# A graph network on one core: a pick behind each tile addition in the last 26 merge turns

## The chip, the cores and the metric

The kernel runs on one core of a Trainium2 chip. The metric is the device time of one execution in microseconds (us), and the lower the better. TensorE (PE in the rows) does the matrix products, VectorE (DVE) the picks and the additions, ScalarE (ACT), GpSimd (POOL) and SyncE (SP) the rest and the transfers.

## The reference

There are 100,000 nodes with 32 features and 50,000 edges, sorted by their destination node. Two layers follow each other; h is a layer norm followed by a relu.

```python
h = jnp.maximum(_layernorm(x, axis=-1), 0.0)
x = x + _L0_gnn_ref(h, edge_index, edge_attr_32, W1, b1, W2, b2)   # edge network, segment_max over col
h = jnp.maximum(_layernorm(x, axis=-1), 0.0)
x = x + _L1_gnn_ref(h, src, dst)                                   # mean over the edges of a node
...
    msg_sum = jax.ops.segment_sum(h[src], dst, num_segments=n)
    deg = jax.ops.segment_sum(jnp.ones_like(dst, dtype=h.dtype), dst, num_segments=n)
    h_N = msg_sum / jnp.maximum(deg, 1.0)[:, None]
```

Only the last step matters here: the sum of edge values into node rows, which is added to x.

## The kernel before

**Tiling.** The edges are cut into C = 392 chunks of 128, eight (NB) to a group, in J = 49 groups. The nodes are cut into NT = 196 tiles of 512 (TILE), held in SBUF as 128 partitions of 4 rows of 32 numbers (`nodes`, TW = 128 columns a tile). Since the edges are sorted by destination, chunks and tiles can be merged as two sorted lists: a list of STEPS = 592 steps names for each step one chunk and one tile, so that every chunk meets every tile that it touches. The steps are done eight to a turn, in M = 74 turns, and each turn in two halves f = 0, 1 of four steps (HALF).

**One step.** VectorE writes a pick, a 128 x 512 matrix of zeros and ones that says which edge of the chunk goes to which node of the tile (`picks`, L694 to L699, the operation on L697). TensorE multiplies it with the chunk's values, which are split into three bf16 parts: 4 x 3 = 12 small products a step (`pair`, L1160), 48 a half, into PSUM bank f (`sum_ps[f]`). VectorE then adds the sums to the node tiles.

**Early and late turns.** In turns 0 to 47 the values of the edges are still being computed, a half's sums are gathered in one window and added by one operation (`add_window`, L872). Turn 48 (J - 1) is the first that TensorE does tile by tile (`tile_turn`). From there on, a half's four sums are added by four operations, one tile each (`add_tiles`, L874 to L879). The tile of a step is worked out on the engine's sequencer from a packed word that is loaded once a turn (`step_word`, L304), and two steps can have the same tile, so each addition waits on the semaphore `added` until the one in front of it has finished.

**Order of the late turns.** All engines run code whose order is written by hand. VectorE runs `sum_turn(i, add_tiles)` for i = 49 to 72 in a hardware loop (L943) and for i = 73 outside it. For each half f it waits for `sum_ready[f]` of turn i - 1, does the four additions of turn i - 1, then writes the four picks of turn i into `pick[:, f]`; the fourth pick raises `pick2_ready[f]`. Turn 73 has one half only, whose sums are added at the very end. TensorE runs `tile_turn` in a hardware loop too (L1201): for each half it waits for `added` (the bank is free, L1192) and `pick2_ready[f]`, does its 48 products and raises `sum_ready[f]`. So each half goes round between the two engines, and while one half is with VectorE the other is with TensorE. SyncE stores two groups of finished tiles a turn to HBM, when `added` is high enough (`store`, L485).

Of the kernel before, what the change touches and what calls it, by code (L numbers as in the profile page):

```python
# [9 lines left out]
ALU = mybir.AluOpType  # L10
# [7 lines left out]
NB = 8  # L18
# [4 lines left out]
HALF = 4  # L23
# [4 lines left out]
def used(eng, signal, count):  # L28

    if not (isinstance(count, int) and count == 0):  # L30
        eng.wait_ge(signal, count)

def gnn_kernel(nc, x, src, dst, edge_attr, W1, b1, W2, b2, out):
# [10 lines left out]
    J = -(-E // GE)  # L45
# [4 lines left out]
    NT = -(-N // TILE)  # L50
    LASTP = (N - (NT - 1) * TILE) // H4
    TG = HALF
    M = -(-(C + NT - 1) // NB)
# [8 lines left out]
    TW = H4 * D  # L62
# [4 lines left out]
    DONE = 2 * (J - 1)  # L67
# [12 lines left out]
    with ExitStack() as ctx:  # L80
        def sb(name, shape, dt=F32):
            return ctx.enter_context(nc.sbuf_tensor(name, shape, dt))

        def sem(name):
            return ctx.enter_context(nc.semaphore(name))

        def sems(name, n=SLOTS):
            return [sem(f"{name}{u}") for u in range(n)]

        nodes = sb("nodes", [P, (NT + HALF - 1) * TW])
        edges = sb("edges", [P, C * 3 * D // 2])
        node_of = sb("node_of", [P, TILE], F16)
        rel = sb("rel", [P, STEPS])
# [3 lines left out]
        pick = sb("pick", [P, 2, HALF, TILE], BF16)  # L98
# [122 lines left out]
        sum_ps = [banks[f] for f in range(2)]  # L221
# [43 lines left out]
        pick2_ready, sum_ready, added = sems("pick2_ready"), sems("sum_ready"), sem("added")  # L265
# [5 lines left out]
        def cols(v, at, n):  # L271
            return v[:, at:at + n] if isinstance(at, int) else v[:, bass.ds(at, n)]
# [28 lines left out]
        def step_word(eng, i):  # L301

            row = steps[0:1, i:i + 1] if isinstance(i, int) else steps[0:1, bass.ds(i, 1)]
            _, v = nc.values_load_multi_w_load_instructions(  # L304
                row, engines=(eng.engine,), min_val=0, max_val=(1 << FIELD + (NB - 1) * BITS) - 1,
                skip_runtime_bounds_check_because="the word was packed from these fields")
            return v[0]
# [4 lines left out]
        def chunk_of(word, n):  # L312
            first = word & ((1 << FIELD) - 1)
            return (first + more_of(word, n) if n else first).with_bounds(min_val=0, max_val=C - 1)

        def tile_of(word, i, n, top=NT - 1):
            return (i * NB + n - chunk_of(word, n)).with_bounds(min_val=0, max_val=top)
# [240 lines left out]
        def _(dve):  # L558
# [56 lines left out]
            for w, v in enumerate((a_b, t_b)):  # L615
                for ps, o, n in at_ps[w]:
                    n = min(n, STEPS - o)
                    ins = dve.tensor_copy(v[:, o:o + n], ps[:, 0:n])
            link(ins)
            for k in range(NB):  # L620
                ins = dve.tensor_scalar(hot[:, k, :], a_b[0:J, :], float(k), j8[0:J, :], ALU.subtract, ALU.is_equal)
# [6 lines left out]
            for n in range(1, NB):  # L628
                ins = dve.tensor_scalar(step_bits[:, :, n], step_bits[:, :, n], FIELD + (n - 1) * BITS, None,
                                        ALU.logical_shift_left)  # L630
# [8 lines left out]
            for q in range(4):  # L639
                v = same_prev[:, q * GE // 4:(q + 1) * GE // 4]  # L640
                ins = dve.tensor_tensor_scan(prefix[:, q * GE // 4:(q + 1) * GE // 4], v, v, 1.0, ALU.mult, ALU.mult)
# [15 lines left out]
            for table, done in ((rel_last, rel_last_sum), (rel[:, :], rel_sum)):  # L657
                dve.wait_ge(done, 1)
                for n in range(2):
                    part = slice(n * STEPS // 2, (n + 1) * STEPS // 2)  # L660
                    ins = dve.scalar_tensor_tensor(table[:, part], t_b[:, part], -float(TILE), rel_ps[n],
                                                   ALU.mult, ALU.add)
# [4 lines left out]
            for w in range(4):  # L667
                ins = dve.tensor_copy(line[:, w, :], line_ps[w])
# [5 lines left out]
            for w in range(2):  # L674
                ins = dve.tensor_copy(from_rows[0:J, w:w + 1], rows_ps[w])
# [16 lines left out]
            dve.memset(scr[:, 0:8 * P], 0.0).then_inc(weights_zero, 1)  # L692
            dve.wait_ge(table_ready, 1)

            def picks(i, f, table, done):
                for q in range(HALF):
                    ins = dve.tensor_scalar(pick[:, f, q, :], node_of[:, :], cols(table, i * NB + (f * HALF + q), 1),  # L697
                                            None, ALU.is_equal)
                ins.then_inc(done[f], 1)  # L699

            def table_turn(i):
                for f in range(2):
                    used(dve, t_sum[f], i)
                    picks(i, f, rel_last, pick_ready)
# [17 lines left out]
            for h in range(H4):  # L722
                ins = dve.tensor_scalar(none[:, h, :], th_ps[h], 0.0, pcol[:, 1:2], ALU.is_equal, ALU.mult)
            link(ins)
            for h in range(H4):
                ins = dve.scalar_tensor_tensor(by_h[:, h, :], th_ps[h], -1.0, none[:, h, :], ALU.add, ALU.add)
# [141 lines left out]
            def add_window(t, f, word):  # L868
                dve.wait_ge(sum_ready[f], t + 1)
                used(dve, added, t * 2 + f)  # L870
                v = cols(nodes, tile_of(word, t, f * HALF) * TW, HALF * TW)
                dve.tensor_tensor(v, v, sum_ps[f][:, :], ALU.add).then_inc(added, 1)  # L872

            def add_tiles(t, f, word):  # L874
                dve.wait_ge(sum_ready[f], t + 1)
                for q in range(HALF):
                    dve.wait_ge(added, (t - (J - 1)) * NB + (DONE + f * HALF + q))
                    v = cols(nodes, tile_of(word, t, f * HALF + q, NT) * TW, TW)
                    dve.tensor_tensor(v, v, sum_ps[f][:, q * TW:(q + 1) * TW], ALU.add).then_inc(added, 1)  # L879

            def sum_turn(i, add=add_window, halves=2):
                word = None if isinstance(i, int) and i == 0 else step_word(dve, i - 1)
                for f in range(2):
                    if word is not None:
                        add(i - 1, f, word)
                    if f < halves:
                        picks(i, f, rel, pick2_ready)
                    yield

            def third_part(j):  # L890
                into = cols(parts, j * (NB * 3 * D), NB * 3 * D).rearrange("p (k w d) -> p k w d", w=3, d=D)
                dve.wait_ge(hi_ready, j + 1)
                dve.tensor_tensor(rest, val, into[:, :, 0], ALU.subtract).then_inc(rest_ready, 1)
                yield
                dve.wait_ge(mid_ready, j + 1)
                dve.tensor_tensor(into[:, :, 2], rest, into[:, :, 1], ALU.subtract).then_inc(parts_ready, 1)
# [44 lines left out]
            for _ in sum_turn(J - 1):  # L941
                pass
            with dve.Fori(J, M - 1) as i:  # L943
                for _ in sum_turn(i, add_tiles):
                    pass
            for _ in sum_turn(M - 1, add_tiles, halves=1):
                pass
            add_tiles(M - 1, 0, step_word(dve, M - 1))

        @block.scalar  # L950
        def _(act):
# [272 lines left out]
```

## Time and profile before

| | us |
|---|---|
| median of 3 runs | 1754.4 (1751.89 to 1754.47) |
| the profiled execution, its own time | 1756.74 |
| its span in the profile | 1754.9 |
| first addition of one tile to the last one | 1572.08 to 1751.33 |

The profile follows one execution by the hardware profiler. Busy times and waits are given by engine and line of the program. A busy TensorE is modelled from its pipelined products.
### The profile page before, as it was taken

To read this page: it belongs to the slowest core of one execution; us is meant where nothing else is said; L and a number is where in the kernel's file an instruction comes from. 1 tells how busy PE (TensorE), PEld (TensorE's weight loads), DVE (VectorE), ACT (ScalarE), POOL (GpSimd) and SP (SyncE) were. 2 spreads that over 40 slices of the span, in tenths; PEclk is the share of its full clock that TensorE was granted. 3 is DMA by queue.
4 is the path that set the end of the run, shared out by engine and by line. 5 is a ranking of instruction groups with operands and counts; after the bars stand their busy time and mean duration, and the time that the engine had idled before them with its cause. 6 is when DMAs were issued, how large, how long until landed. Compare 5 with 4: busy or idle time off the path is not lost.

```text
span 1754.9 us, 35406 instructions
## 1 busy us (share of the span) xinstructions
PE 1002.0 (57%) x8654; PEld 680.5 (39%) x8655; DVE 1221.2 (70%) x3317; ACT 264.8 (15%) x639; POOL 1158.3 (66%) x1188
## 2 busy tenths in 40 slices
PE   4688881000233345655665553777777767777776
PEld 2333330000222234444444432555555555556665
DVE  8599997889733357767766755667776777666665
ACT  0000004542211112222222211111111111110000
POOL 7777777777777777777777737777777777730000
PEclk9999996555555566667766765555555555555555
DMA  4263005763233346666666656222222222202222
GB/s 51 65 180 89 13 13 134 208 169 90 35 69 71 67 86 119 118 109 118 116 114 117 112 95 138 49 58 49 49 49 58 49 49 49 58 16 70 74 72 77
DMA packets 471757, 145.68 MB, mean 83 GB/s; under 512 B 312665, under 2 KB 471483, under 8 KB 471728
## 3 DMA queue, kind: packets, MB, share of 16 engines
q1 hardware_dynamic: 399818, 111.69, 27.4%
q0 software_dynamic: 37632, 19.54, 8.6%
q10 hardware_dynamic: 34278, 14.16, 3.0%
q14 instruction: 22, 0.18, 0.0%
q8 instruction: 7, 0.11, 0.0%
HBM read 82.74 MB, written 62.53 MB: 83 GB/s over the span
## 4 chain that ended last, share of the span: by engine, by line
POOL 64%; issue 23%; DVE 5%; DVEq 3%; PE 3%; DMA 1%; ACT 0%; POOLq 0%; SPq 0%; ACTq 0%
POOL edges L513 22%; POOL xs L513 21%; POOL nodes L513 20%; DVE nodes L879 3%; DVEq L879 2%; DVE pick L697 2%; PE bank L1145 1%; PE bank L1160 1%; DMA edges<-in_dst 1%; PE bank L1149 0%; DVEq L697 0%; DMA nodes<-x_and_last_edge,idx 0%; DMA xs<-running_max,idx 0%; ACT nodes L1041 0%; DVE nodes L800 0%
## 5 line engine op out<-in xcount | busy, mean ns | idle before, releaser
L1160 PE MATMUL bank<-edges,pick 128*128 x7056 | 440.0, 194 | 169.8 <-DVE pick L697 75.9
L513 POOL DMA_INDIRECT xs<-running_max,idx x392 | 385.7, 984 | 142.9 <-issue 119.2
L513 POOL DMA_INDIRECT edges<-in_x,edges x392 | 391.2, 998 | 125.6 <-issue 122.5
L1160 PEld LDWEIGHTS bank<-edges,pick 128*128 128x128 bf16 x7056 | 365.7, 106 | 277.6 <-issue 243.1
L513 POOL DMA_INDIRECT nodes<-x_and_last_edge,idx x392 | 379.5, 968 | 124.7 <-issue 124.7
L1145 PE MATMUL bank<-nodes,scr 128*128 128x256 f32 x588 | 246.7, 604 | 321.5 <-DVE nodes L800 321.5
L1145 PEld LDWEIGHTS bank<-nodes,scr 128*128 128x128 f32 x588 | 180.8, 317 | 386.3 <-issue 191.7
L697 DVE TENSOR_SCALAR pick<-node_of,edges 128x512 bf16<-128x512 f16 x592 | 175.3, 360 | 12.8 <-PE bank L1117 2.6
L1117 PE MATMUL bank<-pick,edges 128*128 128x512 bf16 x592 | 154.4, 384 | 37.3 <-DVE pick L697 37.0
L697 DVE TENSOR_SCALAR pick<-node_of,rel 128x512 bf16<-128x512 f16 x588 | 175.7, 360 | 0.0
L1149 PE MATMUL bank<-nodes,scr 128*128 128x256 f32 x196 | 66.7, 471 | 136.1 <-ACT nodes L1041 136.1
L778 DVE TENSOR_REDUCE st<-nodes 128x8 f32 (+1 forms) x49 | 20.5, 419 | 156.6 <-DMA nodes<-x_and_last_edge,idx 156.6
L906 DVE TENSOR_TENSOR scr<-xs,scr 128x256 f32<-128x256 f32 x49 | 21.1, 430 | 144.0 <-DMA xs<-running_max,idx 144.0
L879 DVE TENSOR_TENSOR nodes<-nodes,bank 128x128 f32 x204 | 58.6, 287 | 73.2 <-DVE nodes L879 60.2
L1117 PEld LDWEIGHTS bank<-pick,edges 128*128 (+1 forms) x592 | 56.1, 97 | 134.0 <-issue 90.5
L1149 PEld LDWEIGHTS bank<-nodes,scr 128*128 128x128 f32 x196 | 38.8, 220 | 165.0 <-ACT nodes L1041 161.0
L1173 PE MATMUL bank<-zeros 1*128 1x512 bf16 x96 | 57.6, 600 | 46.9 <-DVE nodes L872 31.6
L872 DVE TENSOR_TENSOR nodes<-nodes,bank 128x512 f32 x96 | 65.5, 682 | 11.8 <-issue 5.7
L1033 ACT ACTIVATE nodes<-nodes 128x8 int32 (+1 forms) x49 | 10.5, 215 | 317.7 <-DMA nodes<-x_and_last_edge,idx 317.7
L813 DVE SCALAR_TENSOR_TENSOR carry<-carry,nodes 32x1 f32<-32x1 f32 x196 | 41.7, 213 | 11.5 <-DVE carry L813 0.3
L1044 ACT ACTIVATE nodes<-bank,b_sb 128x256 f32<-128x256 f32 x49 | 35.3, 720 | 73.0 <-PE bank L1149 73.0
L977 ACT ACT_TABLE_LOAD x1 | 1.3, 1283 | 275.9 <-DVE edges L739 275.9
(147 smaller groups left out, 1074.8 us busy)
## 6 DMA issues: line engine op xcount, KB each, us to landing
x_h_gain_of_edge<-nodes SPq DMA_DIRECT2D x147, 128.0 KB, 3.3
scr<-x_h_gain_of_edge SPq DMA_DIRECT2D x49, 384.0 KB
x_and_last_edge<-scr ACTq DMA_DIRECT2D x48, 264.0 KB, 3.0
nodes<-segment_masks SPq DMA_DIRECT2D x98, 128.0 KB
nodes<-in_x SPq DMA_DIRECT2D x48, 256.0 KB
out<-nodes SPq DMA_DIRECT2D x48, 256.0 KB
x_plus_h<-nodes SPq DMA_DIRECT2D x39, 256.0 KB, 3.0
nodes<-x_plus_h SPq DMA_DIRECT2D x39, 256.0 KB, 5.9
```

Source lines behind the costliest of these rows:

```text
L513: pool.indirect_dma_start(rows(k), None, table, bass.IndirectOffsetOnAxis(ap=index[:, c:c + 1], axis=0)).then_inc(landed, 16)
L697: ins = dve.tensor_scalar(pick[:, f, q, :], node_of[:, :], cols(table, i * NB + (f * HALF + q), 1), None, ALU.is_equal)
L813: dve.scalar_tensor_tensor(to, carry[lanes, u:u + 1], pens[u][lanes, 1, EW - 1:EW], local[lanes, EW - 1:EW], ALU.add, ALU.max).then_inc(ca ...
L872: dve.tensor_tensor(v, v, sum_ps[f][:, :], ALU.add).then_inc(added, 1)
L879: dve.tensor_tensor(v, v, sum_ps[f][:, q * TW:(q + 1) * TW], ALU.add).then_inc(added, 1)
L906: dve.tensor_tensor(best, rows2[r], pk[u][:, :, 1], ALU.max).then_inc(best_ready, 1)
L1044: act.activation(msg.rearrange("p (i k) -> p k i", k=NB), msg_ps.rearrange("p (k i) -> p k i", k=NB), ACT.Identity, bias=b2_sb[:, 0:1]).th ...
L1117: ins = pe.matmul(t_ps[b][:, :], cols(mark, i * NB + (n - b * P), P), pick[:, f, q, :], start=begin and n == 0, stop=end and n == NB - 1)
L1145: ins = pe.matmul(hid_ps[:, w * EW:(w + 1) * EW], w1_sb[:, o, w, :], v, start=o == 0, stop=o == 2)
L1149: ins = pe.matmul(msg_ps, w2_sb[:, w, :], hid[:, w * EW:(w + 1) * EW], start=w == 0, stop=w == 1)
L1160: ins = pe.matmul(into[:, h * D:(h + 1) * D], pick[:, f, q, h * P:(h + 1) * P], rows[:, w * D:(w + 1) * D], start=start and w == 0, stop=w ...
L1173: pe.matmul(sum_ps[f][:, :].rearrange("p (q n) -> p q n", n=P), zeros[:, :], zeros[:, :].unsqueeze(1).to_broadcast([1, HALF * TW // P, P]) ...
```

## The change

The helper `picks` gets two arguments: a function that is called ahead of each pick, and whether picks are made at all. `add_tiles` becomes `add_tile`, the addition of one tile, with the wait on `sum_ready` ahead of a half's first. The late turns have a function of their own, `late_turn`, which gives the addition of tile q as the function ahead of pick q. So in each half of turns 49 to 72, and in the first half of turn 73, VectorE does addition, pick, addition, pick and so on, instead of four additions and then four picks. What each operation reads, writes, waits for and raises is the same. TensorE's and SyncE's code is the same.

```diff
-            def picks(i, f, table, done):
+            def picks(i, f, table, done, before_each=lambda q: None, more=True):
                 for q in range(HALF):
-                    ins = dve.tensor_scalar(pick[:, f, q, :], node_of[:, :], cols(table, i * NB + (f * HALF + q), 1),
-                                            None, ALU.is_equal)
-                ins.then_inc(done[f], 1)
+                    before_each(q)
+                    if more:
+                        ins = dve.tensor_scalar(pick[:, f, q, :], node_of[:, :],
+                                                cols(table, i * NB + (f * HALF + q), 1), None, ALU.is_equal)
+                if more:
+                    ins.then_inc(done[f], 1)
...
-            def add_tiles(t, f, word):
-                dve.wait_ge(sum_ready[f], t + 1)
-                for q in range(HALF):
-                    dve.wait_ge(added, (t - (J - 1)) * NB + (DONE + f * HALF + q))
-                    v = cols(nodes, tile_of(word, t, f * HALF + q, NT) * TW, TW)
-                    dve.tensor_tensor(v, v, sum_ps[f][:, q * TW:(q + 1) * TW], ALU.add).then_inc(added, 1)
+            def add_tile(t, f, q, word):
+                if q == 0:
+                    dve.wait_ge(sum_ready[f], t + 1)
+                dve.wait_ge(added, (t - (J - 1)) * NB + (DONE + f * HALF + q))
+                v = cols(nodes, tile_of(word, t, f * HALF + q, NT) * TW, TW)
+                dve.tensor_tensor(v, v, sum_ps[f][:, q * TW:(q + 1) * TW], ALU.add).then_inc(added, 1)
...
+            def late_turn(i, halves=2):
+                word = step_word(dve, i - 1)
+                for f in range(2):
+                    picks(i, f, rel, pick2_ready, lambda q: add_tile(i - 1, f, q, word), f < halves)
...
             with dve.Fori(J, M - 1) as i:
-                for _ in sum_turn(i, add_tiles):
-                    pass
-            for _ in sum_turn(M - 1, add_tiles, halves=1):
-                pass
-            add_tiles(M - 1, 0, step_word(dve, M - 1))
+                late_turn(i)
+            late_turn(M - 1, halves=1)
+            word = step_word(dve, M - 1)
+            for q in range(HALF):
+                add_tile(M - 1, 0, q, word)
```

What stands on VectorE in the loop of the late turns, from the first half's first addition (TENSOR_TENSOR) to its second, before (REGISTER_ALU and ISA are register operations of the sequencer):

```order
L879 TENSOR_TENSOR nodes<-nodes,bank0 128x128
L877 REGISTER_ALU
L879 ISA [waits added]
L879 REGISTER_ALU
L879 ISA
L879 TENSOR_TENSOR nodes<-nodes,bank0 128x128
```

The same place in the changed kernel, whose lines are numbered anew (L882 is the addition, L699 the pick):

```order
L882 TENSOR_TENSOR nodes<-nodes,bank0 128x128
L699 ISA
L699 TENSOR_SCALAR pick<-node_of,rel 128x512
L880 REGISTER_ALU
L882 ISA [waits added]
L882 REGISTER_ALU
L882 ISA
L882 TENSOR_TENSOR nodes<-nodes,bank0 128x128
```

A pick with its register operation now stands between the addition and the wait of the next. At the end of the loop's body the row before was:

```order
L697 TENSOR_SCALAR pick<-node_of,rel 128x512
L697 ISA
L697 TENSOR_SCALAR pick<-node_of,rel 128x512
L943 REGISTER_ALU
L943 COMPARE_AND_BRANCH
```

and in the changed kernel it is:

```order
L882 ISA
L882 TENSOR_TENSOR nodes<-nodes,bank1 128x128
L699 ISA
L699 TENSOR_SCALAR pick<-node_of,rel 128x512
L950 REGISTER_ALU
L950 COMPARE_AND_BRANCH
```

One pick is left between the last addition and the branch, where there were four.

## Rows read from the trace of the kernel before

**Rows 1.** The page: the span, and the chain that ended last, by engine.
```profile
span 1754.9 us, 35406 instructions
...
POOL 64%; issue 23%; DVE 5%; DVEq 3%; PE 3%; DMA 1%; ACT 0%; POOLq 0%; SPq 0%; ACTq 0%
```

**Rows 2.** Windows (stretch, then length, busy of PE, PEld, DVE, ACT, POOL, PEclk, DMA, GB/s).
```profile
1572.08:1742.25 170.17, 123.02 (x2302) 105.67 (x2299) 103.58 (x385) 0.00 (x0) 0.00 (x0) 0.50 0.23 68
...
1568.93:1574.23 5.30, 5.21 (x96) 4.42 (x96) 2.54 (x9) 0.00 (x0) 0.00 (x0) 0.50 0.01 3
```

**Rows 3.** Waits from 1575 to 1742 us (total us, times, longest).
```profile
DVE nodes L879 <- DVE nodes L879: 54.8, 141, 0.8
...
PE bank L1160 <- DVE nodes L879: 24.1, 24, 1.4
PE bank L1160 <- DVE pick L697: 22.5, 23, 1.2
```

**Rows 4.** Timeline of one late turn (start, length, engine, line, operation, [idle before]).
```profile
1600.82 2.56 PE L1160 MATMUL bank<-edges,pick 128*128 x48 [0.93 <-DVE pick L697]
1600.83 0.29 DVE L879 TENSOR_TENSOR nodes<-nodes,bank 128x128 f32 x1 [0.46 <-issue]
...
1602.81 0.29 DVE L879 TENSOR_TENSOR nodes<-nodes,bank 128x128 f32 x1 [0.36 <-DVE nodes L879]
1603.01 1.14 DVE L697 TENSOR_SCALAR pick<-node_of,rel 128x512 bf16<-128x512 f16 x4
1604.06 0.28 DVE L879 TENSOR_TENSOR nodes<-nodes,bank 128x128 f32 x1
...
1604.38 2.60 PE L1160 MATMUL bank<-edges,pick 128*128 x48 [1.01 <-DVE nodes L879]
1604.83 0.29 DVE L879 TENSOR_TENSOR nodes<-nodes,bank 128x128 f32 x1 [0.49 <-DVE nodes L879]
...
1606.33 1.13 DVE L697 TENSOR_SCALAR pick<-node_of,rel 128x512 bf16<-128x512 f16 x4
...
1607.91 2.55 PE L1160 MATMUL bank<-edges,pick 128*128 x48 [0.93 <-DVE pick L697]
1607.92 0.29 DVE L879 TENSOR_TENSOR nodes<-nodes,bank 128x128 f32 x1 [0.45 <-issue]
```

**Rows 5.** Pieces of the chain of waits in another turn (start, length, what).
```profile
1649.29 0.06 DVEq L943
...
1650.44 0.30 DVE nodes L879
1650.77 0.09 DVEq L879
...
1651.11 0.30 DVE nodes L879
...
1652.42 0.09 DVE nodes L879
...
1652.58 0.07 DVEq L697
...
1653.14 0.09 DVEq L879
```

**Rows 6.** Timeline of turn 48 on TensorE.
```profile
1568.93 5.30 PE L1160 MATMUL bank<-edges,pick 128*128 x96 [0.69 <-issue]
```

**Rows 7.** TensorE's sequencer by line: the branch at 1652.7 us and the next wait.
```profile
L1201 PEldq COMPARE_BRANCH  x1: 215/215/215, 1652.7 to 1652.7; - x1
...
L1192 PEldq ALU_OP  x1: 36/36/36, 1653.6 to 1653.6; - x1
```

**Rows 8.** Waits of SyncE from 1560 us on.
```profile
SPq L485 <- DVE nodes L879: 167.5, 24, 42.5
```

**Rows 9.** Timeline of the end.
```profile
1746.23 2.53 PE L1160 MATMUL bank<-edges,pick 128*128 x48 [1.07 <-DVE nodes L879]
...
1751.33 0.29 DVE L879 TENSOR_TENSOR nodes<-nodes,bank 128x128 f32 x1 [0.47 <-DVE nodes L879]
```

More of the change, by code:

```diff
@@ L872, in add_window, with sum_turn @@
                 dve.tensor_tensor(v, v, sum_ps[f][:, :], ALU.add).then_inc(added, 1)
-            def add_tiles(t, f, word):
-                dve.wait_ge(sum_ready[f], t + 1)
-                for q in range(HALF):
-                    dve.wait_ge(added, (t - (J - 1)) * NB + (DONE + f * HALF + q))
-                    v = cols(nodes, tile_of(word, t, f * HALF + q, NT) * TW, TW)
-                    dve.tensor_tensor(v, v, sum_ps[f][:, q * TW:(q + 1) * TW], ALU.add).then_inc(added, 1)
-            def sum_turn(i, add=add_window, halves=2):
+            def add_tile(t, f, q, word):
[4 more added lines that the diff above has]
+                dve.tensor_tensor(v, v, sum_ps[f][:, q * TW:(q + 1) * TW], ALU.add).then_inc(added, 1)
+            def sum_turn(i):
                 word = None if isinstance(i, int) and i == 0 else step_word(dve, i - 1)
@@ L884, in sum_turn @@
                     if word is not None:
-                        add(i - 1, f, word)
-                    if f < halves:
-                        picks(i, f, rel, pick2_ready)
+                        add_window(i - 1, f, word)
+                    picks(i, f, rel, pick2_ready)
                     yield
+            def late_turn(i, halves=2):
+                word = step_word(dve, i - 1)
+                for f in range(2):
+                    picks(i, f, rel, pick2_ready, lambda q: add_tile(i - 1, f, q, word), f < halves)
             def third_part(j):
```

## The prediction

> **What bounds the kernel now.** I start with the page [rows 1]. Over the whole span GpSimd's gathers hold 64% of the chain that ended last, so most of the kernel is out of this change's reach. The change touches only what comes after: from the first addition of a single tile at 1572.08 us to the last at 1751.33 us [rows 9], 179 of 1754.9 us. The windows view of that stretch [rows 2] shows no work on ScalarE and GpSimd, and neither TensorE (123.0 of 170.2 us) nor VectorE (103.6 of 170.2 us) full. It holds 24 turns, from the first addition of the loop's first turn to the first addition of turn 73, so a turn takes 170.17 / 24 = 7.09 us.
>
> Who waits for whom is in the waits view [rows 3]. VectorE waits 54.8 us for its own additions, 141 times, and not once for TensorE. TensorE waits 46.6 us for VectorE, 47 times, which is once a half. So VectorE sets the pace, and the pace is not its work but the gap between two additions: each waits until the one in front of it has finished, and then works out its tile. The timeline of a turn shows it [rows 4]: additions of 0.29 us with 0.36 to 0.49 us idle ahead of each, then four picks in 1.14 us with nothing between them.
>
> **The step from one addition to the next.** The pieces of the chain [rows 5] give it: an addition starts at 1650.44, the sequencer gets past the wait at 1650.77, and the next addition starts at 1651.11. That is 0.33 us until the wait opens and 0.34 us of register operations behind it, 0.67 us in all; the steps of the turn in [rows 4] (1600.83 to 1602.81) are 0.66 us each. Between additions VectorE's datapath is free from about 0.20 us after the start of one (the first pick starts there, 1602.81 to 1603.01) to 0.66 us.
>
> **What the change takes away.** A pick occupies 0.26 us: four take 1.14 us and the addition behind them starts 1.05 us after the first pick's start [rows 4], 1.05 / 4. It fits into the free 0.46 us. The pick's own register operation also stands ahead of the wait, and the sequencer has time for it: the operation for the following pick starts 0.16 us after an addition's start (1652.42 to 1652.58, [rows 5]), and the wait opens at 0.33 us. I take the step with a pick in it as 0.66 us, unchanged. Bounds: the pick can cost nothing, or all of its 0.26 us, if the wait is only looked at when the pick is through; I take nothing, because in [rows 5] the sequencer passes an addition's wait at 1653.14 while the four picks that began at about 1652.62 still run (the same picks in [rows 4] last 1.14 us). Both ends stay for the range.
>
> **VectorE's turn.** Seven steps of 0.66 us are 4.62 us. The eighth goes through the branch: it starts at 1649.29, and the next turn's first addition at 1650.44, so 1.15 us [rows 5]. In the new order one pick instead of four stands ahead of it: 0.16 us to the operation behind the pick's and one register operation of about 0.08 us more, so the branch comes 0.24 us after the last addition. 0.24 + 1.15 = 1.39 us. Together 6.01 us, where the old turn was 7.09 us.
>
> **TensorE's turn is next in line.** Two halves without any wait take 5.30 us: turn 48, whose picks lay ready [rows 6]. Then the loop's branch. The half that starts with the addition at 1650.44 [rows 5], as the one at 1600.82 does with that at 1600.83, takes 2.56 us [rows 4] and ends at 1653.00; the branch is taken up at 1652.7, its sequencer stands at the next wait at 1653.6 [rows 7], and from there I estimate 0.3 us to the first product: the wait on the picks is one register operation behind, and in [rows 4] a product starts 0.23 us after the picks have ended (1604.15 to 1604.38). So the gap between the last product and the first of the next turn is at least 1653.86 - 1653.00 = 0.86 us, and TensorE's turn 5.30 + 0.86 = 6.16 us. I take TensorE to bound the new turn, narrowly.
>
> **The round trip of a half** is a third bound. VectorE's visit: three steps (1.98 us), 0.20 us to the last pick's start and 0.35 us for it (1.14 less three times 0.26), 2.53 us. TensorE starts 0.23 us later for one half, 0.45 us for the other (1606.33 + 1.13 to 1607.91), and takes 2.56 us; then VectorE's first addition follows after 0.3 us (at the end [rows 9] the products stop at 1748.76, and three steps of 0.29 + 0.47 us ahead of 1751.33 is 1749.05) to 0.45 us. That is 5.6 to 6.0 us, below 6.16.
>
> **The sum.** A turn goes from 7.09 to 6.16 us, 0.93 us less, and 24 of them give 22.3 us. In turn 73 four picks come out of the way, which is 4 x 0.26 less what the additions outside the loop make longer, about 0.8 us. The end is as before: 2.53 us of products, four additions alone, the last store. Total 23.1 us. Everything ahead of turn 49 keeps its operations and order: 0. SyncE costs nothing: it waits for VectorE for 167.5 us there [rows 8], and and its two stores a turn take 0.23 of the DMA engines' time over the stretch [rows 2], which becomes 0.23 x 7.09 / 6.16 = 0.26. What is late next is TensorE's branch, its load of the step's word and its 96 products. The profiled execution, 1756.7 us by its own time, would become 1733.6 us; it stands 2.3 us above the median of the runs, so from the median 1754.4 I get **1731.3 us**.
>
> **The rivals.** *A, faster still: VectorE or the round trip sets the turn, 6.0 us.* TensorE's busy share rises from 0.72 to about 0.84, and if its clock went from 1.2 to 2.4 GHz, or if its branch hid more than I read from two rows, TensorE would not be the bound. Then 24 x 1.08 + 0.8 = 26.7 us, 1727.7 us. Against the clock: in turn 48 TensorE is busy 5.21 of 5.30 us at a granted 0.50 [rows 2]. The Trainium skill (TensorE: Matmul & The Clock Gate, "Part 1: The HAM clock gate") says that the slow clock is the default and that activity releases it. By that rule the denser turns could be granted the fast clock; the rows so far don't bear it out. Chance 0.10.
>
> *B, the slow step.* The second addition of the second half comes 0.77 us after the first (1604.06 to 1604.83), 0.11 us more than the others, and that first one had started straight behind a pick. If an addition so near to a pick always passes on 0.11 us, the steps are 0.77 us and VectorE's turn 8 x 0.11 = 0.88 us longer than 6.01: 6.89 us. Gain 24 x 0.20 + 0.8 = 5.6 us, 1748.8 us. Against: the new picks end 0.1 us ahead of the next addition. It may as well be the place in the code, once a turn, and then 6.01 + 0.11 = 6.12 us is still hidden by TensorE's 6.16. Chance 0.10.
>
> *C, slower: the gap can't be filled.* If the wait between two additions is looked at only when the pick is through, or if the gap is the engine's own draining, each pick adds its whole 0.26 us to a step: 0.92 us. Then a turn is 7 x 0.92 + 1.39 + 0.26 = 8.09 us, 1.00 us more than now, and the time 1754.4 + 24 = 1778 us. It decides from a step of 0.81 us on: (7.09 - 1.39) / 7. A step near that gives no change, 1754 us. For it: 54.8 us of waits [rows 3] whose inside no row shows. Against: a pick starts 0.20 us after an addition that lasts 0.29 us [rows 4], and picks follow each other every 0.26 us though one lasts 0.35 us, so operations overlap and no draining stands between them. The Trainium skill speaks for C: VectorE: DVE Perf Modes, "The DRAIN you can't avoid", says that after each operation the next does not start until the pipeline is empty, and that leaving out semaphores gains nothing. By it the sum would be +24 us; by the rows it is -23.1 us. I go by the rows. Chance 0.05, and 0.03 for about no change.
>
> *D, the change doesn't do what it says.* The order of the instructions shows the pick between addition and wait in all halves, so I give this nothing.
>
> **How the numbers follow.** My forecast has 0.72: its turn lies between 6.1 us and 6.55 us (both engines and the round trip are within 0.2 us of each other, so each can make the other late), which is 1730 to 1741 us. With A the range 1725 to 1742 us holds 0.82; B, C and no change are left out. A measurement here can tell about 0.2% (3.5 us) from no change. Forecast, A and B are faster by more: 0.92. No change 0.03, C 0.05.
>
> **What would show it.** Right: additions about 0.66 to 0.77 us apart with one pick in each gap; the 141 waits of an addition for an addition mostly gone or short; TensorE's idle time once a turn, near 0.9 us and ended by "issue", not by a pick; VectorE waiting for `sum_ready`, some 0.1 to 0.2 us a turn; a turn of 6.16 us. Wrong: steps of 0.8 us or more (C), TensorE still idle 0.9 us twice a turn behind the picks (B), a granted clock above 0.50 (A), or a turn whose two halves differ because one of the waits moved.

## The result

| | before | changed |
|---|---|---|
| median of 4 runs, us | 1754.43 | 1728.62 |
| lowest to highest, us | 1751.89 to 1758.40 | 1727.35 to 1729.75 |
| span of the profiled execution, us | 1754.9 | 1726.7 |
| start of the first to start of the last addition of one tile, us | 1572.08 to 1751.33: 179.25 | 1566.93 to 1723.07: 156.14 |
| one late turn, us | 7.09 | 6.16 |

The ratio of the runs is 0.9851 (95% interval 0.9831 to 0.9870), 25.8 us between the medians. Of the two traces, the late turns save 179.25 - 156.14 = 23.1 us; the rest of the difference in span lies ahead of them, where the program is the same.

The windows view of the changed kernel, over the same 24 turns as in [rows 2]:

```profile
1566.93:1714.75 147.82, 123.27 (x2304) 106.24 (x2301) 106.03 (x385) 0.00 (x0) 0.00 (x0) 0.50 0.27 78
```

147.82 / 24 = 6.16 us a turn. TensorE's busy time is that of before (123.3 and 123.0 us) in 22.4 us less. VectorE's is 2.4 us more (106.0 instead of 103.6 us): a pick by itself takes 0.35 us, where four in a row took 1.14 us. The granted clock is still 0.50, and the DMA share went from 0.23 to 0.27. Its waits from 1575 to 1712 us, beside [rows 3]:

```profile
PE bank L1167 <- DVE nodes L882: 20.1, 23, 0.9
DVE nodes L882 <- PE bank L1167: 18.3, 22, 0.8
DVE nodes L882 <- issue: 7.0, 35, 0.2
```

The 141 idle stretches between two additions are gone: each addition still waits for the one in front of it, but a pick runs meanwhile. TensorE is put down as waiting once a turn instead of twice, and VectorE once a turn. The timeline of one turn tells what these are (L1167 is TensorE's product, as L1160 was in [rows 4]):

```profile
1646.87 2.57 PE L1167 MATMUL bank<-edges,pick 128*128 x48 [0.17 <-issue]
1647.24 0.29 DVE L882 TENSOR_TENSOR nodes<-nodes,bank 128x128 f32 x1 [0.83 <-PE bank L1167]
1647.44 0.35 DVE L699 TENSOR_SCALAR pick<-node_of,rel 128x512 bf16<-128x512 f16 x1
1647.91 0.29 DVE L882 TENSOR_TENSOR nodes<-nodes,bank 128x128 f32 x1
...
1649.23 0.29 DVE L882 TENSOR_TENSOR nodes<-nodes,bank 128x128 f32 x1
...
1649.90 0.29 DVE L882 TENSOR_TENSOR nodes<-nodes,bank 128x128 f32 x1
...
1650.33 5.28 PE L1167 MATMUL bank<-edges,pick 128*128 x96 [0.89 <-DVE nodes L882]
1650.67 0.29 DVE L882 TENSOR_TENSOR nodes<-nodes,bank 128x128 f32 x1 [0.22 <-issue]
...
1651.98 0.29 DVE L882 TENSOR_TENSOR nodes<-nodes,bank 128x128 f32 x1
...
1653.37 0.29 DVE L882 TENSOR_TENSOR nodes<-nodes,bank 128x128 f32 x1 [0.83 <-PE bank L1167]
```

An addition starts at 1647.24, its pick 0.20 us later, the next addition at 1647.91: the step is 0.67 us with a pick in it, where it was 0.67 us without one. The first step of the second half (1649.90 to 1650.67) is 0.77 us, as before (1604.06 to 1604.83 in [rows 4]). TensorE's 96 products of a turn now run with 0.1 to 0.2 us between the halves and 0.89 us at the loop's branch. That pause of 0.89 us is put down to an addition that had been over for 0.1 us; it is nearly the 0.86 us that the branch alone was reckoned to take. VectorE's 0.83 us ahead of 1653.37 are put down to TensorE, but they are the branch of VectorE's own loop: the step across it is 1.39 us (1651.98 to 1653.37), and it stays between 1.38 and 1.40 us in the run `short_after` below, where a third of TensorE's late products is left out.

The end, beside [rows 9]: 2.53 us of products and then additions alone, as it was.

```profile
1717.94 2.53 PE L1167 MATMUL bank<-edges,pick 128*128 x48 [0.84 <-DVE pick L699]
...
1723.07 0.29 DVE L882 TENSOR_TENSOR nodes<-nodes,bank 128x128 f32 x1 [0.47 <-DVE nodes L882]
```

### The profile page after: what moved, and what is told of

Its sections match the earlier page's. It is cut to its first block, busy times and chain, and to the rows that moved or that the text cites. A ratio compares the mean times of both kernels' runs of the same rounds, so it can differ in the third digit from the quotient of the medians.

```text
span 1726.7 us, 35390 instructions
## 1 busy us (share of the span) xinstructions
PE 997.3 (58%) x8638; PEld 678.6 (39%) x8655; DVE 1226.7 (71%) x3317; ACT 265.2 (15%) x639; POOL 1151.8 (67%) x1188
## 4 chain that ended last, share of the span: by engine, by line
POOL 64%; issue 23%; PE 4%; DVE 4%; DVEq 2%; DMA 1%; ACT 0%; POOLq 0%; SPq 0%; ACTq 0%
POOL edges L513 22%; POOL xs L513 22%; POOL nodes L513 20%; PE bank L1167 2%; DVE pick L699 2%; DVEq L882 2%; PE bank L1152 2%; DVE nodes L882 1%; DMA edges<-in_dst 1%; PE bank L1156 0%; DVEq L880 0%; DVEq L304 0%; ACT nodes L1048 0%; DMA nodes<-x_and_last_edge,idx 0%; DMA xs<-running_max,idx 0%
## 5 line engine op out<-in xcount | busy, mean ns | idle before, releaser
L1167 PE MATMUL bank<-edges,pick 128*128 x7056 | 439.9, 194 | 146.0 <-issue 69.4
L513 POOL DMA_INDIRECT xs<-running_max,idx x392 | 381.7, 974 | 142.9 <-issue 119.2
L1167 PEld LDWEIGHTS bank<-edges,pick 128*128 128x128 bf16 x7056 | 367.1, 107 | 252.3 <-issue 219.1
L1152 PEld LDWEIGHTS bank<-nodes,scr 128*128 128x128 f32 x588 | 176.2, 309 | 387.9 <-issue 194.2
L699 DVE TENSOR_SCALAR pick<-node_of,rel 128x512 bf16<-128x512 f16 x588 | 189.5, 363 | 0.0
L699 DVE TENSOR_SCALAR pick<-node_of,edges 128x512 bf16<-128x512 f16 x592 | 175.6, 361 | 13.5 <-PE bank L1124 3.2
L1156 PEld LDWEIGHTS bank<-nodes,scr 128*128 128x128 f32 x196 | 39.1, 222 | 164.5 <-ACT nodes L1048 160.4
L882 DVE TENSOR_TENSOR nodes<-nodes,bank 128x128 f32 x204 | 58.7, 288 | 47.5 <-PE bank L1167 21.1
```

What stands on the lines that cost most here:

```text
L513: pool.indirect_dma_start(rows(k), None, table, bass.IndirectOffsetOnAxis(ap=index[:, c:c + 1], axis=0)).then_inc(landed, 16)
L1152: ins = pe.matmul(hid_ps[:, w * EW:(w + 1) * EW], w1_sb[:, o, w, :], v, start=o == 0, stop=o == 2)
L1156: ins = pe.matmul(msg_ps, w2_sb[:, w, :], hid[:, w * EW:(w + 1) * EW], start=w == 0, stop=w == 1)
L1167: ins = pe.matmul(into[:, h * D:(h + 1) * D], pick[:, f, q, h * P:(h + 1) * P], rows[:, w * D:(w + 1) * D], start=start and w == 0, stop=w ...
```

## The experiments

Each run was profiled, and the turn is read in the same way in all: it is the stretch from the loop's first addition of one tile to the first addition of turn 73, divided by 24. A step is the time from the start of one addition to the start of the next. Ratios are against runs of the kernel before on the same chip. The windows rows below start and end at these two additions.

### control and again: where the other microseconds come from

`control` is the kernel before and `again` the changed one, both without an edit.

> The kernel before, unchanged. It shows how far two executions of one program differ ahead of the late turns: my theory of the 2.7 us by which the change gained more than the 23.1 us predicted is that they come from the part ahead of the late turns, which the change doesn't touch, and are chance from run to run. Expected: ratio 1.000 within 0.2%, a late stretch (first to last addition of one tile) of 179.2 us within 0.3 us, while its start moves by some us between profiles. Rival: the late stretch itself varies by 2 us or more.

> The changed kernel, once more. By the theory above the late stretch is 156.1 us within 0.3 us again (a turn of 6.16 us), and the gain in the runs lies between 22 and 27 us. Rival (the change also makes something ahead of the late turns faster, by the place of the code): the first addition of one tile comes 5 us earlier than in the kernel before again, in every profile, and the gain stays near 26 us.

`control`: ratio 0.9999 (0.9986 to 1.0011), 12 runs from 1747.78 to 1755.63 us. `again`: ratio 0.9873 (0.9853 to 0.9893), which is 22.3 us of 1752.19; between the medians it is 21.4 us.

```profile
1570.40:1740.53 170.13, 123.00 (x2302) 105.72 (x2299) 103.54 (x384) 0.00 (x0) 0.00 (x0) 0.50 0.23 68
```
```profile
1569.03:1716.80 147.77, 123.21 (x2304) 105.89 (x2301) 105.92 (x384) 0.00 (x0) 0.00 (x0) 0.50 0.27 78
```

The late turns repeat within 0.05 us (170.17 and 170.13, 147.82 and 147.77), while their start moves: 1572.08 and 1570.40 us for the old program, 1566.93 and 1569.03 for the changed one, and from 1563.72 to 1573.18 in the other experiments, whose earlier part is the same. So the gain of the change is the 23.1 us of the late turns, and what the medians show more or less (25.8 and 21.4 us) fits the spread of the part ahead.

### first_half and second_half: one half each

```diff
 for f in range(2):
-    picks(i, f, rel, pick2_ready, lambda q: add_tile(i - 1, f, q, word), f < halves)
+    if f == 0:                      # second_half: f == 1
+        picks(i, f, rel, pick2_ready, lambda q: add_tile(i - 1, f, q, word), f < halves)
+    else:
+        for q in range(HALF):
+            add_tile(i - 1, f, q, word)
+        if f < halves:
+            picks(i, f, rel, pick2_ready)
```

> Only the first half of each late turn has a pick behind each addition; the second half has four additions and then four picks, as before. VectorE's own turn: 4 steps of 0.66 and 3 of 0.66 to 0.77 and 1.79 through the branch, 6.4 to 6.5 us. Round trip of the second half: 3.28 us visit, 0.45 to TensorE, 2.56 of products, 0.43 back, 6.7 us. By my theory (three bounds, the longest decides) a turn is 6.7 us, a gain of 24 x 0.39 = 9 us. Rival (VectorE's idle time alone counts): 6.45 us, a gain of 15 us.

> Only the second half of each late turn is interleaved. VectorE's own turn: 3 steps of 0.66, 1.26 past the four picks, 0.77, 2 of 0.65 and 1.39 through the branch, 6.7 us; the round trip of the first half is 3.32 + 0.23 + 2.56 + 0.42 = 6.5 us. By my theory a turn is 6.7 us, a gain of 9 to 10 us, and the two gains of one half each (9 and 9) add up to less than the 23 of both. Rival (each half gives its share): 9 + 14 = 23.

```profile
1567.50:1732.70 165.20, 123.07 (x2302) 105.68 (x2299) 105.81 (x384) 0.00 (x0) 0.00 (x0) 0.50 0.24 70
```
```profile
1563.72:1724.40 160.68, 123.17 (x2304) 105.88 (x2301) 103.60 (x385) 0.00 (x0) 0.00 (x0) 0.50 0.25 72
```

`first_half`: 165.20 / 24 = 6.88 us a turn, ratio 0.9971 (0.9956 to 0.9987). It is 0.2 us above my 6.7 and far from the rival's 6.45. VectorE waits for TensorE here: the step from the first half's last addition to the second half's first is 1.03 to 1.10 us in turns 50 to 72, where it is 0.66 us without a wait. The size was off because I took the second half's visit as 3.28 us; with its long first step it is 0.77 + 0.65 + 0.65 + 0.20 + 1.14 = 3.41 us, and 3.41 + 0.45 + 2.56 + 0.47 = 6.89 us. `second_half`: 160.68 / 24 = 6.70 us, as expected, ratio 0.9940 (0.9921 to 0.9958); here no step is longer than VectorE's own. The turns give back 0.21 and 0.39 us where both together give 0.93: the half that isn't interleaved holds the turn, in `first_half` by the round trip and in `second_half` by VectorE's own turn. That the gains of the two are not shares of one sum is what tells the three bounds from a mere count of idle time.

### two_picks: how much room the gap has

```diff
                         ins = dve.tensor_scalar(pick[:, f, q, :], node_of[:, :],
                                                 cols(table, i * NB + (f * HALF + q), 1), None, ALU.is_equal)
+                        if spare:
+                            extra = scr[:, (f * HALF + q) * EW:(f * HALF + q + 1) * EW].bitcast(BF16)
+                            ins = dve.tensor_scalar(extra, node_of[:, :],
+                                                    cols(table, i * NB + (f * HALF + q), 1), None, ALU.is_equal)
...
-                    picks(i, f, rel, pick2_ready, lambda q: add_tile(i - 1, f, q, word), f < halves)
+                    picks(i, f, rel, pick2_ready, lambda q: add_tile(i - 1, f, q, word), f < halves, True)
```

> The changed kernel with one more operation behind each pick of the late turns: the same pick once more, into unused memory (it doubles the picks and leaves nothing out). My theory: VectorE is free from 0.20 to 0.66 us in each step, a pick takes 0.26 of it, so a second one overruns the gap by 0.06 us only: steps of 0.72 to 0.73 us, VectorE's turn 6.11 + 8 x 0.06 = 6.6 us and the round trip of the second half 6.11 + 0.26 + 3 x 0.06 = 6.55 us, so a turn of 6.6 us, 24 x 0.44 = 10.6 us slower than the changed kernel. Rival (the gap is no free time, the picks' cost went down in another way, or the wait is looked at only behind the picks): each step grows by 0.26 us or more, a turn of 8.2 us, 50 us slower than the changed kernel.

```profile
1640.09 0.28 DVE L886 TENSOR_TENSOR nodes<-nodes,bank 128x128 f32 x1
1640.29 0.34 DVE L699 TENSOR_SCALAR pick<-node_of,rel 128x512 bf16<-128x512 f16 x1
1640.55 0.34 DVE L703 TENSOR_SCALAR scr<-node_of,rel 128x512 bf16<-128x512 f16 x1
1640.82 0.28 DVE L886 TENSOR_TENSOR nodes<-nodes,bank 128x128 f32 x1
```

In this timeline of `two_picks` the step is 0.73 us with two picks in it. The turn is 156.48 / 24 = 6.52 us (from 1573.18 to 1729.66), 0.36 us more than the changed kernel's (0.44 expected), for 8 more picks of 0.26 us: 2.1 us of work cost 0.36 us. The rival's 8.2 us, by which every step would grow by 0.26 us, did not come. The ratio is 0.9933 (0.9910 to 0.9955), still faster than before. The gap is free time, up to about 0.46 us of it.

### short_after: TensorE's products made fewer

```diff
-                    for w in range(3):
+                    for w in range(2 if start else 3):
...
-                                        stop=w == 2 and (start or (stop and h == H4 - 1)))
+                                        stop=w == (1 if start else 2) and (start or (stop and h == H4 - 1)))
```

It leaves out the third part of the edge values in the late turns, 16 of 48 products a half. It ran once, in 1729.08 us, so only its trace is used.

> The changed kernel with two of the three products of each pick and row block in the late turns: it leaves out the third part of the edge values there, 16 of 48 products a half. TensorE's half goes from 2.56 to about 1.8 us. My theory (TensorE's 6.16 us bounds the turn, VectorE's own 6.11 us is right behind it): a turn of 6.11 us, only 0.05 us less, and VectorE's step between the halves 0.66 instead of 0.71 us. Rival (something that includes TensorE's products, the round trip, holds both): a turn of 5.4 to 5.6 us.

```profile
1568.75:1715.22 146.47, 90.59 (x1536) 70.64 (x1536) 105.84 (x385) 0.00 (x0) 0.00 (x0) 0.50 0.27 79
```
```profile
PE bank L1167 <- DVE pick L699: 51.1, 44, 1.3
DVE nodes L882 <- issue: 24.0, 45, 0.9
```

146.47 / 24 = 6.10 us: with a third of TensorE's late work gone the turn falls by 0.06 us only, to the 6.11 us expected. Now TensorE waits twice a turn for picks (the first of these rows, 1.2 us each), and VectorE for nothing but its own sequencer. So 6.10 us is VectorE's own turn, right under the 6.16 us.

### pick_first and unroll_pe: TensorE's side

`pick_first` puts each pick of the late turns ahead of its addition; `unroll_pe` takes two turns of TensorE's late loop at a time.

```diff
                 for q in range(HALF):
-                    before_each(q)
+                    if not pick_ahead:
+                        before_each(q)
                     if more:
+                        if pick_ahead and q == 0:
+                            dve.wait_ge(sum_ready[f], i)
                         ins = dve.tensor_scalar(pick[:, f, q, :], node_of[:, :],
                                                 cols(table, i * NB + (f * HALF + q), 1), None, ALU.is_equal)
-                if more:
+                        if pick_ahead and q == HALF - 1:
+                            ins.then_inc(done[f], 1)
+                    if pick_ahead:
+                        before_each(q)
+                if more and not pick_ahead:
                     ins.then_inc(done[f], 1)
```
```diff
-            with pe.Fori(J, M - 1) as i:
-                tile_turn(i)
+            with pe.Fori(0, (M - 1 - J) // 2) as n:
+                tile_turn(n * 2 + J)
+                tile_turn(n * 2 + (J + 1))
```

> Each pick of the late turns stands ahead of its addition instead of behind it. VectorE's visit to a half then ends with an addition, and TensorE's release comes about 0.26 us earlier; the branch comes one register operation earlier too, VectorE's turn 5.98 us, the round trip 5.85 us. My theory (TensorE's own 6.16 us bounds): a turn of 6.16 us, the time of the changed kernel within 1 us. Rival (the round trip of the second half bounds the changed kernel): a turn of 6.0 us or less, 4 us faster. It also tells where the step of 0.77 us comes from: if from the place in the code, it goes or stands elsewhere; if from the half, it stays the fifth.

> The changed kernel with TensorE's loop of the late turns over two turns at a time, so that every second branch (0.37 us by TensorE's sequencer) goes. TensorE's own turn is then 5.98 us in the mean. My theory: VectorE's 6.11 us bounds, a turn of 6.11 us, 1.2 us in all. Rival (TensorE's branch is not on the path): 6.16 us as before.

```profile
1570.77:1717.90 147.13, 123.11 (x2300) 105.77 (x2297) 109.21 (x384) 0.00 (x0) 0.00 (x0) 0.50 0.27 79
```
```profile
1610.57 2.61 PE L1174 MATMUL bank<-edges,pick 128*128 x48 [0.84 <-DVE nodes L889]
1613.34 1.31 PE L1174 MATMUL bank<-edges,pick 128*128 x24 [0.16 <-issue]
...
1647.19 0.29 DVE L889 TENSOR_TENSOR nodes<-nodes,bank 128x128 f32 x1
...
1647.89 0.29 DVE L889 TENSOR_TENSOR nodes<-nodes,bank 128x128 f32 x1
```
```profile
PE bank L1167 <- DVE pick L699: 9.6, 19, 0.6
PE bank L1167 <- DVE nodes L882: 8.8, 10, 1.0
```

`pick_first` (the first two fences): 147.13 / 24 = 6.13 us, ratio 0.9856 (0.9836 to 0.9875), which is the changed kernel's time. VectorE's releases come earlier, and its own turn is shorter: its second turn takes 6.05 us (first additions at 1577.17 and 1583.22). Yet from the fifth turn to the last but one the turns take 6.10 to 6.17 us, and VectorE waits for TensorE between the halves in each. TensorE's pauses stay what they were in the changed kernel: from 1590 to 1700 us they are 0.12 and 0.88 us in the mean, between the halves and at the branch, against 0.13 and 0.88 us there. A shorter round trip brings 0.03 us, so TensorE's own turn is about 6.13 us. The long step has gone: the second half's first step (1647.19 to 1647.89) is 0.70 us. `unroll_pe` (the last fence, its waits from 1580 to 1700 us) ran once, in 1734.21 us, so only its trace is used: (1719.62 - 1572.00) / 24 = 6.15 us, where I expected 6.11. The long pause at the branch comes in ten turns of the stretch (the second of these rows), half of all, and TensorE waits for picks instead, 19 times and 0.5 us each: what the branch gave back turned into a wait for VectorE. Its turns alternate, 6.10 to 6.13 us and 6.16 to 6.18 us from 1597 us on, but for the last. The traces fit this reading: the turn with the branch is TensorE's as before, and the one without it can't be shorter than VectorE's 6.10 us, so half of the branches brings next to nothing.

### early_addr, early_before and early_unroll: the address ahead of the wait

```diff
+            held = dve.alloc_register("held")
...
+                dve.reg_mov(held, tile_of(word, t, f * HALF + q, NT) * TW)
+                at = dve.snap(held, min_val=0, max_val=NT * TW)
                 dve.wait_ge(added, (t - (J - 1)) * NB + (DONE + f * HALF + q))
-                v = cols(nodes, tile_of(word, t, f * HALF + q, NT) * TW, TW)
+                v = cols(nodes, at, TW)
```

`early_addr` makes this edit in the changed kernel, `early_before` in the kernel before, and `early_unroll` adds to `early_addr` the late loop of TensorE over four turns at a time.

> The changed kernel, with the tile's address worked out into a register ahead of the wait on the addition in front, so that one register operation instead of three to four stands between that wait and the addition. Steps go from 0.66 to about 0.47 us, VectorE's turn from 6.10 to 4.8 us, the round trip of the second half from 6.11 to 5.5 us. My theory: TensorE's own 6.13 us (the turn of the run with the pick ahead, where it never waited) bounds, a turn of 6.13 us, no more than 1 us faster than the changed kernel. Rival (TensorE's turn has a wait in it that a faster VectorE removes): a turn of 5.9 us or less.

> The kernel before, four additions and then four picks, with the same early address and nothing interleaved. Steps of 0.47 us: VectorE's turn 7.09 - 6 x 0.19 - 0.15 = 5.8 us, the round trip of the second half 6.88 - 3 x 0.2 - 0.1 = 6.2 us. My theory (the idle time between additions was what the change used, and it can be had in two ways): a turn of 6.13 to 6.2 us, 22 us faster than the kernel before, nearly the whole gain without any interleaving. Rival (the order itself is what matters): a turn above 6.6 us.

> Interleaved, early address, and TensorE's loop of the late turns over four turns at a time, so that three of four branches go (0.33 us each by the gap that unroll_pe showed, 0.86 to 0.53 us). TensorE's own turn: 6.13 - 0.75 x 0.33 = 5.88 us. My theory: with VectorE at 4.8 us and the round trip at 5.5 us TensorE alone bounds, a turn of 5.88 us, 24 x 0.28 = 6.6 us faster than the changed kernel. Rival (code fetched for the longer body, or another bound near 6.1 us): 6.1 us.

All three missed. `early_addr` is slower than the changed kernel: 6.47 us a turn, ratio 0.9905 (0.9877 to 0.9932). Its pieces of the chain of waits in one step, the additions at 1640.19 and 1640.89:

```profile
1640.19 0.08 DVE nodes L886
1640.27 0.09 issue
1640.36 0.09 DVEq L882
1640.45 0.07 DVE pick L699
1640.52 0.03 issue
1640.55 0.19 DVEq L882
1640.74 0.05 issue
1640.79 0.05 DVEq L886
1640.85 0.05 issue
1640.89 0.08 DVE nodes L886
```

The wait's operation (L886) runs at 1640.79, 0.60 us after the addition started, though an addition's end lets it pass after 0.33 us (1650.44 to 1650.77 in [rows 5]). Ahead of it the sequencer works through the address, one operation of which now takes 0.19 us. So the step is 0.70 us because the sequencer's own operations fill it. Moving them did not take them away: of the 0.66 us of a step, the wait is 0.33 us, in which the sequencer has room for the pick's one operation, but not for the address as well.

The windows of `early_addr`, `early_unroll` and `early_before`, in this order:

```profile
1566.58:1721.84 155.26, 123.01 (x2299) 105.63 (x2295) 105.96 (x385) 0.00 (x0) 0.00 (x0) 0.50 0.26 74
```
```profile
1569.48:1724.72 155.24, 123.52 (x2298) 105.63 (x2294) 105.94 (x384) 0.00 (x0) 0.00 (x0) 0.50 0.26 75
```
```profile
1572.36:1732.93 160.57, 122.89 (x2297) 105.92 (x2293) 105.47 (x385) 0.00 (x0) 0.00 (x0) 0.50 0.25 72
```

`early_unroll` has the same turn as `early_addr` (155.24 and 155.26 us), so with VectorE this slow TensorE's branches cost nothing; ratio 0.9910 (0.9889 to 0.9930). `early_before`, with nothing interleaved: 160.57 / 24 = 6.69 us, ratio 0.9937 (0.9918 to 0.9957). There the sequencer has no pick between two additions, and the early address helps: 0.40 us a turn. It is a second way to the idle time, but it gives less than half of what the interleaving gives, and the turn lies where the rival (the order itself is what matters, above 6.6 us) had it. The steps fell to 0.55 us only, not to 0.47: the address keeps the sequencer busy until 0.46 us after an addition's start, so it and not the addition in front sets the step here too. The step across the branch grew from 1.79 to 1.92 us, and VectorE waits for TensorE between the halves for about 0.08 us.

### unroll_both: a candidate

The edit of `unroll_pe`, and the same for VectorE's loop around `late_turn`.

> The changed kernel with both VectorE's and TensorE's late loops over two turns at a time, addresses as in the changed kernel. TensorE's own turn 5.97 us, VectorE's 5.95 us in the mean, but the round trip of the second half has no branch in it and stays 2.63 + 0.45 + 2.56 + 0.47 = 6.11 us. My theory: it bounds, a turn of 6.05 to 6.11 us, 1 to 2.5 us faster than the changed kernel. Rival (engines' own turns bound, not the round trip): 5.97 us, 4.5 us faster.

```profile
1565.10:1709.25 144.15, 123.13 (x2303) 105.86 (x2300) 105.87 (x385) 0.00 (x0) 0.00 (x0) 0.50 0.28 80
```
```profile
1643.53 0.29 DVE L882 TENSOR_TENSOR nodes<-nodes,bank 128x128 f32 x1 [0.69 <-PE bank L1168]
1644.14 0.29 DVE L882 TENSOR_TENSOR nodes<-nodes,bank 128x128 f32 x1
...
1646.31 0.29 DVE L882 TENSOR_TENSOR nodes<-nodes,bank 128x128 f32 x1 [0.39 <-PE bank L1168]
1646.93 0.29 DVE L882 TENSOR_TENSOR nodes<-nodes,bank 128x128 f32 x1
```

144.15 / 24 = 6.01 us, below my 6.05 to 6.11 and near the rival's 5.97. By the times in the trace, the round trip I had reckoned with was too long, since the steps became shorter in this program: 0.61 us (1643.53 to 1644.14) and 0.62 us (1646.31 to 1646.93) in the one body of the loop. Its late stretch is 3.3 us shorter than the changed kernel's, by one profile of each: 1717.94 - 1565.10 = 152.84 against 156.14 us. Its ratio is 0.9856 (0.9831 to 0.9882), within the intervals of the changed kernel, so the runs don't show it to be faster.

## Why the prediction was right, and where its steps were off

- **The sum.** Forecast 23.1 us and 1731.3 us; measured 1728.6 us in the median. The late stretch alone lost 179.25 - 156.14 = 23.1 us. The 24 turns gave 22.35 us (22.3 forecast) and the end the remaining 0.76 us (0.8 forecast: there are 9.08 us from the first addition of turn 73 to the last one before, 8.32 after). The sum took the steps outside the loop to become longer; they are 0.75 us in both kernels. The 0.76 us come from two steps: the one between the halves of turn 73, 1.26 before and 0.82 us after, and the one ahead of the last four additions, 1.05 and 0.72 us. The 2.7 us between forecast and median are within what the part ahead of the late turns moves from run to run.
- **The step keeps its length with a pick in it.** Right, 0.67 and 0.67 us, and `two_picks` shows the room directly. This refutes rival C, whose steps of 0.92 us were to make the time 1778 us. The prediction set a rule of the Trainium skill against this (VectorE: DVE Perf Modes, "The DRAIN you can't avoid"), that the next operation does not start until the pipeline is empty. It left out what the same paragraph adds: "A next op that is not held starts earlier". The trace agrees with that: the pick starts 0.20 us into an addition of 0.29 us. So the page, read whole, speaks for the overlap and not for C.
- **VectorE's own turn.** Mis-sized: 6.01 us forecast, 6.10 us measured by `short_after`. The term that was short is the first step of the second half, 0.77 us; I had seen it and left it out of the sum, as an "if", in rival B. The branch's 1.39 us was right: the step across it is 1.38 to 1.40 us in `short_after`.
- **TensorE's own turn.** Forecast 6.16 us, measured 6.13 us in `pick_first`, where a shorter round trip gained no more. The pause at the branch is 0.84 to 0.90 us, 0.86 forecast. The working of the 0.86 is not exact: 1653.6 and an estimated 0.3 us make 1653.9, so 0.9 us by the row as it is printed. And the halves do not follow each other without a pause in the loop, as they were taken to: there are 0.12 to 0.17 us between them.
- **The round trip.** Mis-sized at 5.6 to 6.0 us, since the long step lies in the second half's visit: 0.77 + 0.65 + 0.65 + 0.20 + 0.35 = 2.62 us and with 0.45 + 2.56 + 0.47 it is 6.10 us. It can't be told from VectorE's own turn in the changed kernel.
- **"I take TensorE to bound the new turn, narrowly."** Right in the main, and the margin is a few hundredths. Between the first of the 24 turns and the last, VectorE's steps are as long as in `short_after`, but for one: the step from the first half's last addition to the second half's first, where it waits for TensorE's second half. It is 0.66 to 0.68 us in nine turns, 0.71 to 0.73 us in twelve and 0.79 us in one. So VectorE's own turn of 6.10 us is reached in some turns, and TensorE adds 0.04 us in the mean. TensorE's own pauses are the same when VectorE releases it earlier (`pick_first`). Since the bounds of 6.10, 6.10 and 6.13 us lie so near to each other, less work for TensorE gains 0.06 us, an earlier release 0.03 us and half of its branches 0.01 us.
- **Rival A** (6.0 us) did not happen: the granted clock stayed at 0.50, 1.2 GHz, while TensorE's busy share rose from 0.72 to 0.83 (123.27 of 147.82 us). By the Trainium skill (TensorE: Matmul & The Clock Gate, "Part 1: The HAM clock gate") activity releases the slow clock; in these turns it did not. **Rival B** (6.89 us): its long step exists, but once a turn; the other steps with a pick in them stay at 0.66 us.
- **What the profile was to show.** The waits for additions are gone, as forecast. The label was not: TensorE's pause is put down to an addition, not to "issue". VectorE's wait for TensorE is 0.04 us a turn in the mean, between the halves, less than the 0.1 to 0.2 us forecast.

## What to carry to other kernels

Where operations on one engine wait for each other in a row, look at what the engine's datapath and its sequencer do inside the gap: here a pick of 0.26 us with one register operation went into a gap of 0.46 us at no cost, and a second one cost only what it ran over. Do it for every part of a loop that two engines pass back and forth, since the part left as it was holds the turn. Before moving register operations ahead of a wait, add up all that the sequencer does in a step; it is a resource like the others.

## What the runs showed that I had not expected

- **The sequencer can be the bound of a step.** With the address ahead of the wait the step grew from 0.66 to 0.70 us with a pick in it; one register operation took 0.19 us there, others 0.04 to 0.09 us.
- **A step of 0.77 us among steps of 0.66 us.** It stands at the first step of the second half in the kernel before, the changed one, `first_half`, `second_half`, `short_after` and `unroll_pe`, whether picks stand between the additions or not. With the early address the same step is 0.11 to 0.12 us longer than the others too, and it is 0.70 us or less in `pick_first` and `unroll_both`, where the code ahead of it is of another length. In the changed kernel the 0.11 us lie between two register operations of the sequencer: the second starts 0.23 us after the wait's operation (1650.23 and 1650.46 us), 0.12 us in the other steps. That speaks for the place in the code and against the pick beside it; the cause was not isolated.
- **The same steps at 0.61 us** in one of the two bodies of `unroll_both` and 0.66 us in the other (1650.29 to 1650.94). The source of the two differs in the turn's number only, but the sequencer doesn't run the same operations. These are its register operations of the addition's line in seven steps of the first body and in three steps of the second, with shortest, median and longest duration in ns:

```profile
L882 DVEq ALU_OP  x14: 45/45/45, 1643.9 to 1647.9; - x14
...
L882 DVEq FUSED_REGOPS  x7: 90/90/90, 1644.0 to 1648.0; - x7
```
```profile
L882 DVEq FUSED_REGOPS  x6: 85/90/91, 1649.9 to 1651.5; - x6
...
L882 DVEq ALU_OP  x3: 45/45/45, 1650.1 to 1651.4; - x3
```

A step has two short ones and a long one in the first body, one short and two long ones in the second. The one that differs stands at the wait and takes 0.04 to 0.05 us more, which is about the difference of the steps.
